# Attention step: order of projections, grouping of TensorE turns, and joint root calculations

**Profiler page.** How to read it: one execution, slowest core, us unless ns; L and a number is a source line. 1 busy time by engine, 2 the same in 40 slices (tenths; PEclk the granted TensorE clock), 3 DMA queues, 4 the chain that set the end, 5 groups by cost and what they waited for, 6 DMA issues and landing times. The chain is left out here.

```text
span 1165.6 us, 27434 instructions
## 1 busy us (share of the span) xinstructions
PE 1090.0 (94%) x8498; PEld 963.3 (83%) x8499; DVE 827.3 (71%) x1718; ACT 680.8 (58%) x2324; POOL 683.3 (59%) x881
## 2 busy tenths in 40 slices
PE   5899999999999999999999999848999799999997
PEld 3688888888888888888888888737877799998886
DVE  5878878887887887888788787647444556663666
ACT  5667775776776677677667767422244355553222
POOL 4677776777777677777767777532765000003773
PEclk9899999999999999999999999769999899999999
DMA  8111211121121112112111211154676444444664
GB/s 290 36 43 47 62 61 46 42 78 42 46 68 53 46 46 74 43 45 72 48 46 51 69 38 34 37 166 156 214 250 214 132 136 131 133 128 141 203 208 127
DMA packets 103152, 113.72 MB, mean 98 GB/s; under 512 B 10169, under 2 KB 90434, under 8 KB 102722
## 3 DMA queue, kind: packets, MB, share of 16 engines
q1 hardware_dynamic: 89666, 87.89, 24.1%
q0 software_dynamic: 6144, 16.79, 4.3%
q10 hardware_dynamic: 7296, 8.46, 2.4%
HBM read 62.76 MB, written 50.33 MB: 97 GB/s over the span
## 5 line engine op out<-in xcount | busy, mean ns | idle before, releaser
L399 ACT ACTIVATE sq_junk<-qk 128x128 bf16<-128x128 f32 x640 | 188.5, 298 | 58.3 <-DVE qk L541 58.0
L1204 POOL DMA_INDIRECT ex_all<-sorted_y,slot x64 | 66.3, 1036 | 185.7 <-DMA sorted_y<-raw_p 166.5
L343 POOL TENSOR_TENSOR rnorm<-meansq,neg_half 128x4 f32<-128x4 f32 x160 | 161.5, 1010 | 12.5
L62 PE MATMUL yb<-wo_h,ot_h 128*128 128x256 f32 x512 | 155.6, 304 | 12.6 <-DVE ot_l L648 12.6
L528 DVE TENSOR_TENSOR qt_l<-turn,qt_h 128x512 f16<-128x512 f32 x128 | 85.6, 689 | 89.1 <-ACT qt_h L489 89.1
L64 PE MATMUL yb<-wo_h,ot_l 128*128 128x256 f32 x512 | 145.2, 284 | 0.0
L63 PE MATMUL yb<-wo_l,ot_h 128*128 128x256 f32 x512 | 144.7, 283 | 0.0
L348 POOL TENSOR_TENSOR qk<-qk,rnorm 128x512 f32<-128x512 f32 x128 | 133.2, 1040 | 10.0
L325 POOL TENSOR_TENSOR probs<-probs,row_max 128x512 f32<-128x512 f32 x64 | 68.9, 1076 | 98.9 <-DVE row_max L565 98.9
L399 ACT ACTIVATION_READ_ACCUMULATOR sq_junk<-qk 128x1 f32 x640 | 121.5, 190 | 0.0
L541 DVE TENSOR_TENSOR qk<-work,bias 128x512 f32<-128x512 f32 x160 | 105.9, 679 | 18.5 <-PE work L64 18.5
(11 more groups left out here) (217 smaller groups left out, 3465.3 us busy)
## 6 DMA issues: line engine op xcount, KB each, us to landing
sorted_x<-zeros SPq DMA_DIRECT2D x32, 288.0 KB, 2.7
raw_p<-sorted_x SPq DMA_DIRECT2D x36, 256.0 KB, 2.8
sorted_y<-raw_p SPq DMA_DIRECT2D x36, 256.0 KB, 2.2
xt<-in_x_dram SPq DMA_DIRECT2D x32, 128.0 KB, 2.2
ct<-in_ctx_dram SPq DMA_DIRECT2D x32, 128.0 KB, 2.2
xr<-in_x_dram SPq DMA_DIRECT2D x32, 128.0 KB, 2.0
x_scratch<-x SPq DMA_DIRECT2D x32, 128.0 KB, 1.7
x_scratch<-xn SPq DMA_DIRECT2D x32, 128.0 KB, 1.8
```

Source lines behind the costliest of these rows:

```text
L62: eng.matmul(out, stat_hi, mov_hi, start=first, stop=False)
L343: pool.tensor_tensor(rnorm[:, s], meansq[:, s], neg_half[:, s], ALU.pow).then_inc(rn_ready, 1)
L399: ins_ = act.activation(sq_junk[:, col:col + HD], qk[:, col:col + HD], ACT.Square, scale=1.0 / QK_GAIN, accum_out=sumsq[:, 4 * j + h:4 * j ...
```

**Timings so far.**

| what | before |
|---|---|
| median of 3 runs | 1167.39 us (1165.69 to 1168.54) |
| the profiled execution / its span | 1167.33 us / 1165.6 us |
| TensorE, VectorE, ScalarE, GpSimd busy | 94%, 71%, 58%, 59% |
| one step (second half of the scores, start 402.24 to start 424.87) | 22.63 us |
| in that step: first projection starts, first output product starts | 402.95, 416.56 |
| one projection of six products (start 404.43 to start 405.83) | 1.40 us |
| TensorE's granted clock, 60 to 720 us | 1.00 of full speed |

**Computes.**

```
x: 64 x 64 x 256 (4096 tokens), 16 query heads, 4 key/value heads, head size 128
q = rmsnorm(layernorm(x) @ Wq + bq);  k = rmsnorm(ctx @ Wk + bk);  v = ctx @ Wv + bv
x = x + tanh(g0) * (softmax(q k^T / sqrt(128)) v) @ Wo
x = x + tanh(g1) * (mixture of 8 experts, top 2, + gated shared FFN)(layernorm(x))
```

**Patch.** TensorE projects v (part 5) ahead of q4 (part 4), except in the first tile, where v comes second. It then turns everything of one kind together: both halves of the probabilities, x2 (with the gate's logits of one tile further back) and the next x; after the weighted values k, q1 and q2; after half of the output product q3 and q4. The x tile and k are turned into bank 4 of work, which held k's and v's projections, and q parts alternate between the two turn banks. On GpSimd the root of k comes ahead of the probabilities' scaling, q1 and q2 share one root instruction, and so do q3 and q4; GpSimd scales all five parts. ScalarE takes the squares of q1, q2 and q3 ahead of the probabilities, and x and q4's squares ahead of the output halves. The waits and counts follow.

```
-        bank_of = (4, 0, 1, 2, 3, 4)
+        X_BANK = 4
+        bank_of = (4, 0, 1, 2, 3, 4)
+        taken_as = (1, 2, 3, 4, 6, 5)
...
+            def head_roots(t, n, first, last):
+                s = slice(4 * first, 4 * last + 4)
+                pool.wait_ge(squared, t * 5 + (last + 1))
+                pool.tensor_tensor(meansq[:, s], sumsq[:, s], eps[:, 1:1 + 4 * (last + 1 - first)], ALU.add
+                                   ).then_inc(ms_ready, 1)
+                pool.wait_ge(ms_ready, t * 3 + (n + 1))
+                pool.tensor_tensor(rnorm[:, s], meansq[:, s], neg_half[:, s], ALU.pow).then_inc(rn_ready, 1)
...
# GpSimd's step
+                    head_roots(t, 0, 0, 0)
                     normalise_probs(t - 1, 0)
                     normalise_probs(t - 1, 1)
-                    rms_norm(t, 0)
-                    for j in range(1, 5):
-                        rms_norm(t, j)
+                    head_roots(t, 1, 1, 2)
+                    for j in range(3):
+                        rms_norm(j)
+                    head_roots(t, 2, 3, 4)
+                    for j in range(3, 5):
+                        rms_norm(j)
...
# ScalarE's step
-                    squares(t, 1)
+                    for j in range(1, 4):
+                        squares(t, j)
+                if has(t, -1):
+                    probs_high(t, 0)
+                    probs_high(t, 1)
...
+                    take_logits(t, 3)
...
+                if has(t, 1):
+                    x_highs(t + 1)
                 if has(t, 0):
                     squares(t, 4)
...
# TensorE's step
+                    for j in (0, 5, 1, 2, 3, 4) if isinstance(t, int) and t == 0 else (0, 1, 2, 3, 5, 4):
+                        project(t, j)
+                if has(t, -1):
+                    turn_probs(t - 1, 0)
+                    turn_probs(t - 1, 1)
...
+                    gate_logits(t, 3)
...
+                    turn_tile(np_, t + 1)
...
                         weighted_values(pp, u)
...
+                    for j in range(3):
+                        turn_qk(t, j)
+                    output_heads(t - 1, 0)
+                    output_heads(t - 1, 1)
+                    turn_qk(t, 3)
+                    turn_qk(t, 4)
+                        pe.wait_ge(o_split, t * 4 - 1)
+                    scores(t, 0)
+                    output_heads(t - 1, 2)
+                    output_heads(t - 1, 3)
                     scores(t, 1)
```

More of the change, by code:

```diff
@@ L97, in attention_pass @@
         neg_half = sb("neg_half", [P, NH + NKV])
-        eps = sb("eps", [P, 5])
+        eps = sb("eps", [P, 1 + 3 * NKV])
         xt = sb("xt", [P, 2, C])
@@ L157, in attention_pass @@
         ms_ready, rn_ready = sem("ms_ready"), sem("rn_ready")
-        normed, normed_act = sem("normed"), sem("normed_act")
+        normed = sem("normed")
         v_high, v_split = sem("v_high"), sem("v_split")
@@ L184, in attention_pass, with done_as @@
         H2 = NH // 2
-        ACT_NORM = 3
+        X_BANK = 4
         bank_of = (4, 0, 1, 2, 3, 4)
+        taken_as = (1, 2, 3, 4, 6, 5)
+        def done_as(t, j):
+            return (1, 3, 4, 5, 6, 2)[j] if isinstance(t, int) and t == 0 else taken_as[j]
         pieces = [
@@ L306, in _ @@
             pool.memset(eps[:, 0:1], LN_EPS).then_inc(pool_consts, 1)
-            pool.memset(eps[:, 1:5], RMS_EPS * HD / QK_GAIN ** 2).then_inc(pool_consts, 1)
+            pool.memset(eps[:, 1:], RMS_EPS * HD / QK_GAIN ** 2).then_inc(pool_consts, 1)
             pool.wait_ge(ident_zero, 1)
@@ L334, in normalise_probs, with rms_norm @@
                                    ALU.mult).then_inc(probs_ready, 1)
-            def rms_norm(t, j):
+            def head_roots(t, n, first, last):
[5 more added lines that the diff above has]
+                pool.tensor_tensor(rnorm[:, s], meansq[:, s], neg_half[:, s], ALU.pow).then_inc(rn_ready, 1)
+                pool.wait_ge(rn_ready, t * 3 + (n + 1))
+            def rms_norm(j):
                 s = slice(4 * j, 4 * j + 4)
                 col = QF if j == 0 else (j - 1) * BANK
[L340 to L346, removed]
                 part = qk[:, col:col + BANK].rearrange("p (h d) -> p h d", d=HD)
@@ L365, in step @@
                     shift(t - 1, 1)
+                if has(t, 0):
+                    head_roots(t, 0, 0, 0)
                 if has(t, -1):
@@ L394, in squares @@
             def squares(t, j):
-                act.wait_ge(proj_taken, t * 6 + (j + 1))
-                wait_for(act, ms_ready, t * 5 + (j + 1) - 5)
+                act.wait_ge(proj_taken, t * 6 + taken_as[j])
+                wait_for(act, ms_ready, t * 3 + (j + 1) // 2 - 2)
                 for h in range(4):
@@ L414, in exponents, with take_logits @@
                 act.activation(probs[:, heads, :], probs[:, heads, :], ACT.Exp).then_inc(expd, 1)
-            turn_x = turn[:, 1, :].rearrange("p (s k n) -> p s k n", s=2, k=KC)
+            def take_logits(t, behind):
+                wait_for(act, lg_done, t - (behind - 1))
+                act.activation(logits[:, bass.ds(t - behind, 1), :], yb[:, 0:NE + 1].unsqueeze(1), ACT.Copy
+                               ).then_inc(lg_taken, 1)
+            turn_x = work[:, X_BANK, :].rearrange("p (s k n) -> p s k n", s=2, k=KC)
             split_high(0)
@@ L429, in step @@
                 if has(t, 0):
-                    squares(t, 1)
+                    for j in range(1, 4):
[3 more added lines that the diff above has]
+                    probs_high(t, 1)
+                if has(t, -2):
+                    act.wait_ge(x2_turned, t - 1)
+                if has(t, -3):
+                    take_logits(t, 3)
                 if has(t, -2):
                     pk, _ = at(k, p, -2)
-                    act.wait_ge(x2_turned, t - 1)
-                    wait_for(act, lg_done, t - 2)
                     turned = yb[:, C:2 * C].rearrange("p (k n) -> p k n", k=KC)
@@ L438, in step @@
                     act.activation(x2_h[:, p, :, :], turned, ACT.Copy).then_inc(x2_high, 1)
[L439 to L446, removed]
+                if isinstance(t, int) and t == T + 1:
+                    take_logits(t, 2)
+                if has(t, 1):
+                    x_highs(t + 1)
                 if has(t, 0):
@@ L454, in step @@
                 for u in range(2):
[L455 to L460, removed]
                     if has(t, -1):
@@ L472, in step @@
                     wait_for(act, s_done, t * 2)
-                    act.activation(kt_h[:, :, :], turn[:, 0, :].rearrange("p (h n) -> p h n", h=NKV),
+                    act.activation(kt_h[:, :, :], work[:, 4, :].rearrange("p (h n) -> p h n", h=NKV),
                                    ACT.Copy, scale=w_small[:, 7:8]).then_inc(qk_high, 1)
[L475 to L478, removed]
                     for j in range(4):
[L480 to L487, removed]
+                        if j == 2:
+                            act.wait_ge(proj_taken, t * 6 + taken_as[5])
+                            for b in range(2):
+                                wait_for(act, pv_done[b], t * 2 - 2)
+                            act.activation(v_own[:, p, 0, :], v32[:, :], ACT.Copy).then_inc(v_high, 1)
                         act.wait_ge(qk_turned, t * 5 + (j + 2))
                         act.activation(qt_h[:, :, 4 * j:4 * j + 4, :],
-                                       turn[:, 1 - j % 2, :].rearrange("p (h b n) -> p b h n", h=4, b=2),
+                                       turn[:, j % 2, :].rearrange("p (h b n) -> p b h n", h=4, b=2),
                                        ACT.Copy).then_inc(qk_high, 1)
@@ L522, in x_lows @@
                 dve.wait_ge(x_high, t + 1)
-                dve.tensor_tensor(xc_l[:, :, :, :], turn[:, 1, :].rearrange("p (s k n) -> p s k n", s=2, k=KC),
+                dve.tensor_tensor(xc_l[:, :, :, :], work[:, X_BANK, :].rearrange("p (s k n) -> p s k n", s=2, k=KC),
                                   xc_h[:, :, :, :], ALU.subtract).then_inc(x_split, 1)
@@ L528, in q_low, with probs_low @@
                 dve.tensor_tensor(qt_l[:, :, 4 * j:4 * j + 4, :],
-                                  turn[:, 1 - j % 2, :].rearrange("p (h b n) -> p b h n", h=4, b=2),
+                                  turn[:, j % 2, :].rearrange("p (h b n) -> p b h n", h=4, b=2),
                                   qt_h[:, :, 4 * j:4 * j + 4, :], ALU.subtract).then_inc(qk_split, 1)
+            def probs_low(t, u):
+                dve.wait_ge(p_high, t * 2 + (u - 1))
+                dve.tensor_tensor(pt_l[:, u, :, :], turn[:, 1 - u, :].rearrange("p (i n) -> p i n", i=GQ),
+                                  pt_h[:, u, :, :], ALU.subtract).then_inc(p_split, 1)
             def add_bias(t, j):
-                dve.wait_ge(proj_done, t * 6 + (j + 1))
+                dve.wait_ge(proj_done, t * 6 + done_as(t, j))
                 if j == 0:
@@ L620, in step @@
                     add_bias(t, 3)
[L621 to L637, removed]
```

(106 more changed lines are left out.)

**Predicted.** TensorE was taken as the limit of 32 attention steps, with ScalarE holding the path behind the projections. 14.2 us plus 8.14 made 22.35 us a step, 0.28 less, 8 us over some 30 steps: 1159 us, between 1145 and 1172.

**Outcome.** Slower: a run takes 0.57% more time than it did.

| what | before | after |
|---|---|---|
| median of 7 runs | 1169.17 us | 1176.35 us |
| ratio of times, 95% interval | | 1.0057 [1.0038, 1.0075] |
| span of the profiled execution | 1165.6 us | 1175.1 us |
| mean step, tile 4 to tile 28 | 22.61 us | 22.79 us |
| first projection of the second tile starts | 37.38 us | 40.34 us |

The mean step is worked out from the starts of ScalarE's copy kt_h, one in each tile: (665.69 - 123.12) / 24 before, (673.46 - 126.56) / 24 after. By the table the attention part became 5.2 us longer: 3.0 us in the first tile (40.34 - 37.38), 4.1 us in the loop after it (748.41 - 741.33 - 2.96), and 1.9 us given back while the pipeline drains. The other 4.3 us of the profiled difference lie in the experts' part, whose code is the same in both.

The account below looks back on a forecast made before the run.

Parts of the forecast that it names:

- Where the path lies: Attention step behind the projections: ScalarE runs one after another until ot_h, then ot_l on VectorE, then the first output product.
- the start of the output product: First output product in an attention step: about 5.8 us after the turns, 14.2 us into the step; it was 13.6.
- 8.4 us counted for six projections: Start of all turns in the step: after the sixth projection, six of 1.40 us.
- their landing on ScalarE: Head of ScalarE's row after the projections: 0.6 us until the first turn lands.
- the 9.02 us: Step behind the first output product before; two turns of 0.44 us moved ahead of it, leaving 8.14.
- A gain of 0.28 us: Whole attention step: sum 22.35 us, 0.28 less; over some 30 steps 8 us.
- About 0.1 us on the change itself: TensorE going between turns and products: about 0.1 us of four turns' 0.44 us is the change itself.
- The 0.44 us that four turns displace: TensorE before: four turns put 0.35 us ahead of the next product, whose successor starts 0.32 us later, not 0.23.
- The 0.5 us a step: TensorE in the attention loop: five of eight groups of turns merged away, estimated at 0.5 us a step.
- The strongest other side: Landing, copies and signals take 0.6 us more than summed: 0.3 us a step more, kernel 1177 us; slower had 0.20.
- GpSimd's joint roots: GpSimd in the attention loop: joint roots and the norm it takes back fit into its idle time.

**Why the prediction was wrong.**

It forecast 1159 us, faster; the kernel took 1176.35 us, 0.6% slower. The main cause is ScalarE's row of work between TensorE's turns and the output product. The change puts the turns of the probabilities, of x2 and of the next x behind the last projection and leaves the step hanging on that row, so what TensorE saves is waited away: its waits for the low halves of the probabilities and of the weighted values (pt_l and ot_l) grew from 10.9 to 23.3 us between 60 and 700 us. The kernel that squared one head of q4 instead of four, which shortens this row and nothing TensorE does, took 1159.73 us, and its wait for ot_l fell from 17.1 to 2.6 us.

1. **Where the path lies** was seen: ScalarE's row from the first turn to ot_h, then VectorE, then the first output product. Its pieces came as summed: two copies of probabilities 1.02 us, logits and two half copies 0.60, x 0.48, squares of q4 1.17. The term that failed is the start of the output product. It was put 14.2 us into the step and came at 14.50: the turns began 0.08 us later than the 8.4 us counted for six projections, their landing on ScalarE took 0.77 us and not 0.6, and from the first copy of ot_h to the product it was 1.98 us and not 1.92; the kernel before already took 2.05 us for it (414.51 to 416.56). In every other step the product came later still, at 14.66. Behind it the steps took 8.23 and 8.17 us and not 8.14; the 9.02 us from which that came was 9.08 us from the product to the next step's first projection. So the mean step is 22.79 us where 22.35 was summed and 22.61 stood before. Over 30 steps the 0.44 us are 13 us of the 17 us missed. A gain of 0.28 us was the difference of two sums of over 20 us; it was smaller than what their terms can be trusted to.

2. **"About 0.1 us on the change itself"** from turns to products was wrong. The 0.44 us that four turns displace is four turns at 0.109 us. With eight more turns in each step as one group the step took 23.67 us, with the same eight spread singly between the output products 23.63 us. The final sum did not contain this term. The 0.5 us a step that were estimated from five groups merged came near what TensorE's own work saves by the regrouping, but for other reasons. That shows in the ledger of one step of each kernel; the rows of the kernel before that it needs are

```profile
412.74 0.38 PE L749 MATMUL work<-pt_h,v_own 64*128 64x256 f32 x2
...
413.64 0.44 PE L693 MATMUL turn<-ident,xn 128*128 128x128 f32 x2
...
414.13 0.51 PE L822 MATMUL yb<-gate_t,x2t 128*128 128x9 f32 x4
414.57 0.39 PE L749 MATMUL work<-pt_h,v_own 64*128 64x256 f32 x2
...
415.47 0.65 PE L722 MATMUL turn<-ident,qk 128*128 128x128 f32 x4
```

   Before, the two halves of the weighted values took 0.90 us each, after, 1.61 us as one stretch (419.10 to 420.71), 0.19 us less. The six projections with the turns of the probabilities and of x2 went from 9.79 us (402.95 to 412.74) to 9.61 us (408.30 to 417.65 and 418.01 to 418.27), and the gate's logits from 0.44 to 0.36 us. Together that is 0.45 us. Against this stand 0.39 us of waiting for the probabilities' low half, which v's projection used to cover, and 0.73 us of waiting for ot_l, where the turns of k in the old step held 0.65 us (1.09 us from the first of four turns to the output product, less 0.44 us). So these two steps come out nearly alike, 22.69 us before (402.95 to 425.64) and 22.73 us after; in the mean the step became 0.18 us longer.

3. **The first tile** had no term at all. There v's projection stands second; it shares bank 4 with k, so it waits 3.14 us for the addition of k's bias, which VectorE does behind two weight pieces of 2.29 us each. TensorE takes its products in order, so q1 to q4 wait as well: q1 starts at 20.98 us, before at 16.27. The second tile starts 2.96 us later. With v put back to the fifth place this start moved from 40.34 to 36.68 us, while the mean step stayed at 22.79 us; by estimate the order is worth about 2 us of it, and a shorter pace of the first products in that execution 2.4 us, less the 0.68 us by which it began late.

4. **The strongest other side** was named rightly, that landing, copies and signals take longer than summed. It needed 0.6 us more for a 0.3 us longer step; the step came 0.44 us above the sum and 0.18 us longer than before. That its 1177 us lie so near the measured time is luck in part, as the first tile's 3 us were not in it.

5. **GpSimd's joint roots** were called free, and the waits show nothing on their account worth counting: TensorE's wait for the scaled parts is one of 0.2 us between 60 and 700 us.

**What to carry to other kernels.**

Before regrouping an engine's work to save changes between kinds, take the cost of a change from start to start, over the item and the one behind it: the first product after a turn hid most of the turn's own time. Where work is moved off a stretch in which another engine was at the same time preparing the next, the preparation comes out in the open; write down that engine's row from the last input to the first product, with the landing at its head, and shorten that row first. Expect another engine right behind it: 0.73 us taken off ScalarE's row gave 0.50 us, because VectorE came next. And read the first and last turn of a pipelined loop by themselves: a special order there has its own banks and queues to wait for.

**What was not expected of the hardware.**

A turn of 128 by 128 f32 values moves TensorE on by 0.109 us alone or in a group, although each row shows 0.27 us of length. The Trainium skill, page "Perfetto Trace Analysis", section "Tensor Engine Instruction (MATMUL, LD_WEIGHTS)", says that the profiler estimates the end of a TensorE instruction; the rows agree, since turns of 0.27 us start every 0.11 us.

The root of eight values a row took 1.64 us on GpSimd and that of four 1.02 us, so one joint root saves 0.40 us and not half (2 x 1.02 - 1.64). The rows are those of GpSimd by shape in the changed kernel, 60 to 700 us:

```profile
L348 POOL TENSOR_TENSOR rnorm<-meansq,neg_half 128x8 f32<-128x8 f32 x56 | 91.8, 1640 | 4.4
...
L348 POOL TENSOR_TENSOR rnorm<-meansq,neg_half 128x4 f32<-128x4 f32 x28 | 28.5, 1017 | 2.2
```
